# Prologue loads and splits re-ordered, two pairs of banks for the first group's projections, and another loop order, in an AdaLN Mamba2 and MoE block

## The diff under test

The input tokens are loaded first, weights in parts with semaphores of their own, small vectors on ScalarE's queue. Each engine runs the whole of group 0's first stage ahead of the loop (the loop's steps for it then start at tile 4), between the pieces of modulation and weight splitting; expert splits go to ScalarE and GpSimd, the high part of W_out to ScalarE. Group 0's projections alternate between banks `pa` and `pe_`. The gates of the first batch use `px` and `py`. The lists of steps in the loop stand in another order on SyncE, GpSimd, ScalarE, VectorE and TensorE. The core of the diff:

```diff
+        def proj_bank(x, i):
+            return pe_ if x.g == 0 and i % 2 else pa
...
+            sp.dma_start(xin[:], x_of(0)).then_inc(s_xin, 16)
...
# GpSimd, ahead of the loop
+            do(n_ve, pool, 0)
+            do(n_rstd, pool, 0)
+            do(n_lo, pool, 0)
+            do(halo, pool, 0)
+            do(n_lo, pool, 2)
+            for k in range(KT):
+                for i in range(2):
+                    cols = slice(i * EC // 2, (i + 1) * EC // 2)
+                    pool.wait_ge(ACT0.sem, ACT0.at[f"ehi{2 * k + i}"])
+                    pool.tensor_tensor(e_lo[:, k, cols], stage_e[k][:, cols], e_hi[:, k, cols].bitcast(F32),
+                                       ALU.subtract).then_inc(POOL0.sem, 1)
...
# ScalarE, ahead of the loop
+            act.wait_ge(DVE0.sem, DVE0.at["m11"])
+            act.wait_ge(s_vec, 16 * len(vectors))
...
+            do(n_h, act, 0)
+            do(n_h, act, 2)
+            do(ca0, act, 0)
+            do(ca1, act, 0)
...
+            e_first(act, 0)
+            do(si2, act, 0)
+            e_first(act, 1)
+            do(gzs, act, 0)
...
# VectorE, ahead of the loop
+            for t in range(T):
+                do(n_xn, dve, t)
+            dve.wait_ge(PE0.sem, PE0.at["mod01"])
+            modulation(dve, (0, 1))
+            do(n_hi, dve, 0)
+            split_w(dve, s_feat, slice(CX, WC))
+            do(n_hi, dve, 2)
+            split_w(dve, s_z, slice(0, CX))
+            dve.wait_ge(s_vec, 16 * len(vectors))
+            do(tA0, dve, 0)
+            do(tB0, dve, 0)
+            do(tC0, dve, 0)
...
# TensorE
-                    else:
+                    elif x.g >= 1:
                         pe.wait_ge(S["tapC"], FT * x.g + i)
+                    elif i >= 2:
+                        pe.wait_ge(S["tapC"], i - 1)
...
+            modulation(pe, ((0, 0), (1, 1)))
+            do(hT_, pe, 0)
+            do(hT_, pe, 2)
+            do(ft0, pe, 0)
+            do(ft1, pe, 0)
+            do(ft2, pe, 0)
+            loaded(pe, s_mod)
...
+            do(ft3, pe, 0)
+            pe.wait_ge(DVE0.sem, DVE0.at["m11"])
+            modulation(pe, ((2, 3), (3, 4)))
+            do(ft4, pe, 0)
+            do(ft5, pe, 0)
+            do(z_, pe, 0)
...
# the loop's list on TensorE, its first lines; the other engines' lists likewise
-                do(G_, pe, n - 7)
+                do(yoff_, pe, n - 7)
                 do(yT_, pe, n - 8)
-                do(ft2, pe, n - 4)
+                do(ft2, pe, n - 4, T)
+                do(e0, pe, n - 13)
+                do(ydiag_, pe, n - 7)
+                do(state_, pe, n - 7)
+                do(h2T_, pe, n - 10)
                 do(e1, pe, n - 13)
-                do(yoff_, pe, n - 7)
-                do(ydiag_, pe, n - 7)
-                do(h2T_, pe, n - 10)
-                do(state_, pe, n - 7)
...
-                do(ydiag_, pe, n - 4)
-                do(xT_, pe, n - 3)
-                do(e0, pe, n - 9)
+                do(G_, pe, n - 3)
```

More of the change, by code:

```diff
@@ L162, in adaln_mamba_moe @@
         ex = sb("ex", [P, 2, NP, DM])
-        s_small = sem("s_small")
-        s_proj = sem("s_proj")
+        s_c = sem("s_c")
+        s_feat = sem("s_feat")
+        s_z = sem("s_z")
+        s_mod = sem("s_mod")
+        s_wo = sem("s_wo")
+        s_vec = sem("s_vec")
         s_exp = sem("s_exp")
@@ L188, in __init__ @@
                 self.at = {step: i + 1 for i, step in enumerate(steps)}
[L190 to L196, removed]
+        POOL0 = Steps("pool_0", ["z_ident", "ident", "neghalf", "eps", "zero", "o_tri", "tri", "s0", "s1", "yeps", "bz"]
+                      + [f"elo{i}" for i in range(4)])
@@ new lines, in adaln_mamba_moe @@
+        ACT0 = Steps("act_0", ["silu_c"] + [f"ehi{i}" for i in range(4)] + [f"wohi{k}" for k in range(XT)] + ["g0", "expa"])
+        PE0 = Steps("pe_0", ["mod01", "grow", "mod23", "g0"])
+        DVE0 = Steps("dve_0", [f"m{j}{k}" for j in range(2) for k in range(KT)] + ["fhi", "flo", "zhi", "zlo"]
+                     + [f"m{j}{k}" for j in range(2, 4) for k in range(KT)] + ["sgn", "abs", "max", "grow"]
+                     + ["ghi", "glo", "wg0", "tmask", "is_lo", "bhi", "blo", "bsel", "bmix"] + [f"eb{t}" for t in range(T)]
+                     + [f"wolo{k}" for k in range(XT)] + ["a_rep"])
@@ L204, in adaln_mamba_moe @@
+        stage_m = [gz[:, 3 * k:3 * (k + 1)].rearrange("p a n -> p (a n)") for k in range(KT)]
+        stage_e = [ex[:].rearrange("p a e n -> p (a e n)"), x2[:, 0:8].rearrange("p a n -> p (a n)")]
         stage_wo = lm[:, 1].rearrange("p h n -> p (h n)").rearrange("p (k n) -> p k n", k=XT)
@@ L225, in __init__, with do @@
                 self.half = slice(self.j * P, (self.j + 1) * P)
-        def do(step, eng, n):
-            if 0 <= n < NTILE:
+        def do(step, eng, n, first=0):
+            if first <= n < NTILE:
                 step(eng, Tile(n))
+        def proj_bank(x, i):
+            return pe_ if x.g == 0 and i % 2 else pa
         def state_before(x):
@@ L242, in adaln_mamba_moe @@
         block = ctx.enter_context(nc.Block())
-        loads = {s_small: [], s_proj: [], s_exp: []}
+        loads = {s_c: [], s_feat: [], s_z: [], s_mod: [], s_wo: [], s_exp: []}
         wv = w_in.rearrange("(k p) n -> p k n", p=P)
         for k in range(KT):
[L247 to L257, removed]
+            loads[s_c].append((stage_m[k][:, 0:2 * DM], w_mod[k * P:(k + 1) * P, 0:2 * DM]))
+            loads[s_mod].append((stage_m[k][:, 2 * DM:6 * DM], w_mod[k * P:(k + 1) * P, 2 * DM:6 * DM]))
+        loads[s_feat].append((stage_w[:, :, CX:WC], wv[:, :, DI:DI + CD]))
+        loads[s_z] += [(stage_w[:, :, 0:ZH], wv[:, :, 0:ZH]),
+                       (stage_w[:, :, ZH:ZD], wv[:, :, DI + CD:]),
+                       (stage_w[:, :, ZD:CX], wv[:, :, ZH:DI])]
+        loads[s_wo].append((stage_wo, w_out.rearrange("(k p) n -> p k n", p=P)))
         loads[s_exp].append((gate_f[:], gate_w.rearrange("(k p) n -> p k n", p=P)))
@@ L261, in adaln_mamba_moe @@
                                  exp_w[:, k * P:(k + 1) * P, :].rearrange("e p n -> p e n")))
+        cond = [(cT[:, k], c_in[:, k * P:(k + 1) * P].rearrange("b p -> p b")) for k in range(KT)]
+        vectors = [(cw[:], conv_w.rearrange("(f p) k -> p f k", p=P)), (cb[:], conv_b.rearrange("(f p) -> p f", p=P))]
+        for dst, src in ((dtb_rep, dt_bias), (a_rep, a_log), (d_rep, d_skip), (gb_rep, gate_b)):
+            vectors.append((dst[:], src.rearrange("(o n) -> o n", o=1).to_broadcast([P, src.shape[0]])))
+        vectors.append((nw[:], norm_w.rearrange("(f p) -> p f", p=P)))
         bias_rows = [(t * 32 + part * NE) for t in range(T) for part in range(3)]
         def loaded(eng, s_part):
-            eng.wait_ge(s_part, 16 * len(loads[s_part]))
+            eng.wait_ge(s_part, 16 * (len(loads[s_part]) + (len(cond) if s_part is s_c else 0)))
         @block.sync
@@ L270, in x_of @@
                 return x_tok[g * GT:(g + 1) * GT].rearrange("(t p) d -> p t d", p=P)
+            sp.dma_start(xin[:], x_of(0)).then_inc(s_xin, 16)
             for s_part, pairs in loads.items():
                 for dst, src in pairs:
-                    with nc.allow_non_contiguous_dma(reason="small vectors, once"):
+                    with nc.allow_non_contiguous_dma(reason="weights, once"):
                         sp.dma_start(dst, src).then_inc(s_part, 16)
@@ L306, in _ @@
                 do(store, sp, n - 16)
-                do(load_xres, sp, n - 7)
+                do(load_L, sp, n - 5)
+                do(put_cs, sp, n - 4)
                 do(load_xres, sp, n - 6)
+                do(load_xin, sp, n + 4, T)
                 do(store, sp, n - 15)
+                do(load_L, sp, n - 4)
                 do(load_xres, sp, n - 5)
+                do(load_L, sp, n - 3)
+                do(load_xres, sp, n - 4)
+                do(load_L, sp, n - 2)
                 do(store, sp, n - 14)
                 do(store, sp, n - 13)
[L313 to L319, removed]
+                do(load_xres, sp, n - 3)
             for i, o in enumerate(s_out):
@@ L457, in _ @@
+            pool.wait_ge(s_vec, 16 * len(vectors))
+            pool.wait_ge(ACT0.sem, ACT0.at["g0"])
             for n in range(0, NTILE + 16, T):
                 do(exb_, pool, n - 14)
-                do(halo, pool, n)
+                do(rs_, pool, n - 7)
+                do(h2lo_, pool, n - 10)
+                do(x2r_, pool, n - 8)
                 do(eall_, pool, n - 14)
-                do(x2r_, pool, n - 8)
+                do(scd_, pool, n - 6)
+                do(xs_, pool, n - 6)
+                do(xd_, pool, n - 6)
+                do(y2_, pool, n - 6)
@@ L482, in _ @@
                 do(y2_, pool, n - 5)
                 do(rstd2_, pool, n - 8)
+                do(eall_, pool, n - 13)
+                do(og_, pool, n - 13)
                 do(out_, pool, n - 13)
+                do(exs_, pool, n - 12)
+                do(exb_, pool, n - 12)
```

(233 more changed lines are left out.)

363 lines of the change are left out of this document (155 added, 208 removed).

## The program it belongs to

```python
mod = (silu(c) @ w_mod).reshape(8, 6, 1, 256)          # sa, ca, ga, sb, cb, gb
ga, gb = (sign(g) * maximum(abs(g), 0.25) for g in (ga, gb))
h = layernorm(x) * (1 + ca) + sa
z, xBC, dt = split(h @ W_in)                           # 512, 768, 8 columns
xBC = silu(causal_dwconv(xBC, conv_w, 4 taps) + conv_b)
xs, B, C = split(xBC)                                  # 8 heads x 64, 128, 128
dt = softplus(dt + dt_bias)
y = ssd(xs, dt, -exp(A_log), B, C) + xs * D            # state-space scan
y = y * silu(z)
y = y * rsqrt(mean(y * y) + eps) * norm_w
x = x + ga * (y @ W_out)
h = layernorm(x) * (1 + cb) + sb
w = softmax(h @ gate_w + gate_b); w = w * (w >= 0.1); w = w / sum(w)
x = x + gb * sum_e w[:, e] * (h @ exp_w[e] + exp_b[e])  # 8 experts
```

## Baseline

| what | value |
|---|---|
| median of three | 2335.11 us |
| profiled execution's own time, its span | 2337.88, 2336.0 us |
| TensorE busy | 2211.5 us (95%) |
| VectorE, ScalarE, GpSimd busy | 75%, 74%, 69% |
| granted TensorE clock in the first slices, later | 0.6, 0.5, 0.9, 0.8, then 0.9 or more |
| a tap on VectorE, 128x512 | 745 ns, x576 |
| split of W_in on VectorE: high copy, subtraction | 1.49, 2.84 us |

### One profiled run, no edit

The page is one execution under the profiler, slowest core; times in us unless marked ns, Lnnn a source line. Parts: engine busy times, 40 slices in busy tenths (PEclk is TensorE's granted clock), DMA queues, the critical chain, the costliest instruction groups (busy, mean ns, idle before and its releaser), DMA issues. The chain is left out here.

```text
span 2336.0 us, 46074 instructions
## 1 busy us (share of the span) xinstructions
PE 2211.5 (95%) x13784; PEld 1872.4 (80%) x13784; DVE 1758.2 (75%) x4008; ACT 1728.4 (74%) x4298; POOL 1613.9 (69%) x1807
## 2 busy tenths in 40 slices
PE   2589999999999999999999999999999999999997
PEld 1468888888888888888888888888888888888875
DVE  4377787777878777888777787877778787778763
ACT  1277778777787877788777787787777878777862
POOL 1144777777777777677777767777777777676776
PEclk6598999999999999999999999999999999999999
DMA  4010112111111111111111111111111112111110
GB/s 115 30 55 28 60 60 64 52 51 64 35 62 60 65 47 55 61 39 60 63 64 47 55 49 48 60 65 56 50 61 35 62 60 65 46 56 55 35 55 19
DMA packets 82884, 126.60 MB, mean 54 GB/s; under 512 B 12656, under 2 KB 65744, under 8 KB 82640
## 3 DMA queue, kind: packets, MB, share of 16 engines
q1 hardware_dynamic: 82640, 123.66, 16.5%
HBM read 106.32 MB, written 17.30 MB: 53 GB/s over the span
## 5 line engine op out<-in xcount | busy, mean ns | idle before, releaser
L861 DVE SCALAR_TENSOR_TENSOR feat<-pa,cw,feat 128x512 f32<-128x512 f32 x576 | 429.1, 745 | 112.0 <-ACT feat L554 103.1
L1153 PE MATMUL pe<-e_hi,h_hi 128*128 128x512 f32 x1024 | 426.9, 417 | 4.0 <-ACT eacc L684 2.3
L1153 PE MATMUL pe<-e_lo,h_hi 128*128 128x512 f32 x1024 | 407.3, 398 | 0.0
L1153 PE MATMUL pe<-e_hi,h_lo 128*128 128x512 f32 x1024 | 407.2, 398 | 0.0
L623 ACT ACTIVATE lm<-lm,lndt 128x128 f32<-128x128 f32 x1024 | 325.8, 394 | 1.1
L613 ACT ACTIVATE lm<-lm,e3in 128x128 f32<-128x128 f32 x1024 | 318.4, 391 | 0.0
L1153 PEld LDWEIGHTS py<-xt,lm 128*128 128x128 f32 x2048 | 242.9, 193 | 51.8 <-DVE lm L917 32.5
L1153 PE MATMUL pa<-h_hi,w_hi 128*128 128x260 f32 x768 | 253.5, 330 | 23.1 <-DVE feat L861 17.1
L1039 DVE SCALAR_TENSOR_TENSOR eacc<-pe,wg,eacc 128x256 f32<-128x256 f32 x512 | 245.2, 479 | 33.5 <-PE pe L1153 18.3
L1153 PE MATMUL py<-xt,lm 128*128 128x64 f32 x2048 | 250.3, 276 | 17.2 <-DVE lm L917 17.2
L554 ACT ACTIVATE feat<-pa,cb,cw 128x512 f32<-128x512 f32 x192 | 149.3, 778 | 155.4 <-PE pa L1153 152.9
(11 more groups left out here) (169 smaller groups left out, 6316.2 us busy)
## 6 DMA issues: line engine op xcount, KB each, us to landing
lm<-cs_rows SPq DMA_DIRECT2D x128, 512.0 KB, 4.1
xin<-_attn_hidden_states_dram SPq DMA_DIRECT2D x32, 512.0 KB, 5.7
xres<-_attn_hidden_states_dram SPq DMA_DIRECT2D x128, 128.0 KB, 3.4
out_dram<-x SPq DMA_DIRECT2D x128, 128.0 KB, 2.0
feat<-in_L_wmod_dram SPq DMA_DIRECT2D x1, 1536.0 KB, 6.8
feat<-in_L_attn_W_in_dram SPq DMA_DIRECT2D x1, 1024.0 KB, 6.5
gz<-in_L_ffn_expert_w_dram SPq DMA_DIRECT2D x1, 1024.0 KB, 9.4
x<-in_L_ffn_expert_w_dram SPq DMA_DIRECT2D x1, 1024.0 KB, 12.0
```

Source lines behind the costliest of these rows:

```text
L861: dve.scalar_tensor_tensor(out=acc, in0=pa[:, :, 1 + j:1 + j + HT], scalar=cw[:, f, j:j + 1], in1=acc, op0=ALU.mult, op1=ALU.add).then_inc ...
L1153: return pe.matmul(o, lhsT=l, rhs=r, start=start, stop=stop, skip_group_check=True)
```

## On the chip

The edit saved 2.5% of the run time.

The changed kernel took 2276.76 us, median of four (2273.35 to 2278.68), against 2334.3 before, now a median of four too: ratio 0.9753, 95% interval 0.9736 to 0.977, so 57.5 us faster. The forecast was 2292.

What follows compares the result with a forecast made beforehand. The prediction took TensorE to bound the loop (busy 559.79 of 568 us). From 2334.3 us it took off some 41 us for the front (26 and 15) and 2 for the loop order: 2292 us, range 2266 to 2318.

Steps and rivals of the forecast that it cites:

- 41 for the front: Before the loop fills: earlier first projection (26 us) plus faster alternating projections (15 us) gain some 41 us.
- The front's early start: Group 0's first feature projection starts near 24 us instead of 50.03, a gain of 26 us.
- 16 us up to the first transpose: Start of the kernel: 13 us for the small loads, 3 for half of the modulation and its copies.
- 8 us from there to the projection: First group: 7 us from transpose to projection as before, and 1 for a split in between.
- Two pairs of banks: Group 0's projections alternate between two bank pairs: first to last takes about 33 us instead of 48.3, 15 less.
- All of the front's lead arrives at the end: After the front, all later work shifts by its gain of some 41 us.
- The loop order: Engines' loop lists: removes no work, can win at most some 28 us of waits or add new ones; 2 us gain.
- The other side: Loop: a new 1.5 us TensorE wait per group, 32 groups, costs 48 us, giving about 2342 us; slower: chance 0.05.

## Looking back

### Why the forecast held, and where its sum was off

The main cause is the front: with the new prologue and the old loop order the kernel took 2299.15 us against 2335.88, 36.7 us less. The new loop order on the old prologue took 2313.8 us, 22.1 us less. Together 58.8, and the whole change measured 57.5 (2276.76 against 2334.3). The forecast had 41 for the front and 2 for the order: the front gave 4 us less, the order 20 more, and the two misses partly cancel.

**The front's early start: right.** The forecast had the first feature projection start near 24 us; it started at 26.24 instead of 50.03. Of its sum, 16 us up to the first transpose came out as 15.3, and 8 us from there to the projection as 10.9. Part of the latter is a split that was to take 1 us: 1536 columns took VectorE 2.70 us while GpSimd did a subtraction, where 2576 columns alone had taken 2.84. In the kernel before, VectorE split all weights before it looked at the first tokens. Loading the tokens first is a needed part of it: with only their load put back behind all weights, the first projection began at 36.83 us and the kernel took 2286.88 us, 10.1 more than with the change. The other 13.2 us of the earlier start (50.03 to 36.83) stayed, so they come from the rest of the new front, where most splits now stand behind; its pieces were not tried one by one.

**Two pairs of banks: right, and to the microsecond by luck.** The forecast took 15 us for the step from 48.3 us between first and last projection to about 33. With one pair put back alone, the kernel took 2292.21 us, 15.4 more. But the stretch itself shrank further than to 33, to 28.5 us (26.24 to 54.70), and with one pair put back it was 47.1: the second pair gave 18.6 us there, and 3 of them didn't reach the end. The clock has a part in the short stretch: the 260-column matmuls of the first two projections took 0.42 us each, those of the next ones, from 32.49 us on, 0.28. Before, they took 0.42 in nearly all of the front, where the granted clock was 0.50, the lower of its two levels (1.2 GHz), in most stretches of 10 us between 20 and 120 us. After, the trace gives it as 1.00 up to 50 us, for the first two projections too, which doesn't fit their 0.42 us.

**All of the front's lead arrives at the end: nearly.** The forecast shifted all later work by 41 us. With the new front alone, the last token projection began 42.3 us earlier, but the first group's decay sums left only 37.3 us earlier, and 36.7 reached the time (in the changed kernel 43.6 and 38.5). In between, TensorE waits 6.03 us (6.59 in the changed kernel) for the second group's normalised tokens, because VectorE is late: it does the remaining splits there, and some of its steps are held up by the expert splits now on GpSimd. The forecast had put those splits into GpSimd's idle time at no cost. The trace shows this; no run took it apart. The timeline of the changed kernel around one such step:

```profile
48.43 2.34 POOL L478 TENSOR_TENSOR e_lo<-ex,e_hi 128x1024 fp32r<-128x1024 f32 x1 [1.59 <-ACT e_hi L746]
48.53 2.78 DVE L1123 SCALAR_TENSOR_TENSOR grow<-lm 8x512 f32<-8x512 f32 x1
```

The same VectorE step took 0.68 us before. It starts 0.1 us after GpSimd's subtraction and ends 0.54 us after that ends (51.31 against 50.77): it waited for nearly all of it. Another, the mix of the expert biases, took 2.48 us instead of 0.48 beside the next subtraction, and the four products behind it 3.13 instead of 1.14: together some 6 us, about the length of TensorE's wait.

**The loop order: the term that was mis-sized.** The forecast put 2 us of gain on it and said it could win at most the 28 us or so of TensorE's recorded waits. It won 22.1 us by itself. It stayed under the bound by luck, since only a part of the gain came out of those waits. The reading behind the 2 us was poor, for two reasons.

First, much of what a late input costs stands in the recorded busy time and not in the waits. Over seven usual groups each, the kernel before and the kernel after:

```profile
367.72:846.56 478.84, 471.75 (x3007) 402.17 (x3006) 378.11 (x869) 376.98 (x939) 353.42 (x392) 1.00 0.17 55
```

```profile
1004.94:1479.08 474.14, 469.15 (x3009) 402.29 (x3008) 394.17 (x869) 358.46 (x927) 344.15 (x393) 1.00 0.17 56
```

The columns are window, length, then busy us and instructions of TensorE's matmuls, weight loads, VectorE, ScalarE and GpSimd, then clock. Seven groups became 4.7 us shorter. Idle time of TensorE fell from 7.09 us (478.84 less 471.75) to 4.99, 2.1 us; the other 2.6 us left its busy time, at the same number of matmuls. By shape, with times and mean ns, before:

```profile
L1153 PE MATMUL pe<-e_hi,h_hi 128*128 128x512 f32 x224 | 92.5, 413 | 0.0
L1153 PE MATMUL pa<-h_hi,w_hi 128*128 128x260 f32 x168 | 54.6, 325 | 0.0
L1153 PE MATMUL py<-xt,lm 128*128 128x64 f32 x448 | 54.4, 274 | 3.6 <-DVE lm L917 3.6
L1153 PE MATMUL pa<-w_hi,h_hi 128*128 128x264 f32 x56 | 19.3, 344 | 0.0
L1153 PE MATMUL pd<-g_hl,h_hi 128*128 128x16 f32 x56 | 14.6, 285 | 0.0
```

And after:

```profile
L1257 PE MATMUL pe<-e_hi,h_hi 128*128 128x512 f32 x225 | 98.6, 438 | 0.0
L1257 PE MATMUL py<-xt,lm 128*128 128x64 f32 x448 | 53.2, 272 | 0.0
L1257 PE MATMUL pa<-h_hi,w_hi 128*128 128x260 f32 x168 | 50.1, 298 | 3.4 <-DVE feat L879 3.4
L1257 PE MATMUL pa<-w_hi,h_hi 128*128 128x264 f32 x56 | 16.6, 296 | 0.0
L1257 PE MATMUL pd<-g_hl,h_hi 128*128 128x16 f32 x56 | 11.8, 235 | 0.0
```

These shapes hold the first matmul of a step; the shapes that only stand inside a step keep theirs (395 ns before, 396 and 395 after for the other two expert shapes). In the timelines of these stretches the first matmul of a feature projection took 0.45 us on average before and 0.34 after, and the others of its shape 0.28 both times. The two projections' shapes lost 4.5 and 2.7 us, the gates' 2.8, the expert one gained 6.1, the other shapes changed by less than 1.5 each: the order trades small delays at the starts of steps, and the net is a gain. Scaled up from seven groups to 31, that is an estimated 9 us out of idle time and 12 out of busy time. It is no single wait. Moving the masked decay product alone to an earlier place in the old VectorE list removed TensorE's 14.7 us behind it, but 19.7 us then stood behind the gated output, and the kernel took 2341.29 us against 2336.04, no faster. Which of the moved steps make the gain stays open.

Second, the old loop order had stretches at a lower granted clock in mid-run that the new one did not have. Of the kernel before:

```profile
880.00:900.00 20.00, 20.00 (x112) 16.42 (x111) 16.09 (x41) 15.04 (x35) 11.49 (x12) 0.91 0.05 15
1430.00:1450.00 20.00, 20.00 (x112) 16.26 (x111) 16.11 (x41) 14.99 (x37) 11.41 (x12) 0.91 0.05 14
1980.00:2000.00 20.00, 20.00 (x114) 16.34 (x113) 15.81 (x38) 14.99 (x36) 11.40 (x12) 0.91 0.03 9
```

And two microseconds out of the first of them:

```profile
892.00:894.00 2.00, 2.00 (x6) 1.51 (x6) 0.86 (x2) 0.05 (x1) 0.00 (x0) 0.50 0.00 0
```

Such a group took 70.3 us (916.88 less 846.56) where its neighbours took 68.4, so three of them cost 5.7 us, about a quarter of what the order gained. The four traces with the new order, on the old front or the new one, had none between 250 and 2140 us; the three with the old order all had them. With the 9 and 12 us above that makes some 27, more than the 22.1 measured; on the old front the new order gave 3.0 us back first, since the first group's decay sums left later (110.14 us against 107.15).

**The other side did not come.** The strongest way to a slower kernel was one new wait of 1.5 us per group; the longest recorded wait of TensorE between 200 and 2140 us was 0.7 us.

### What to carry to other kernels

Ask of a prologue what the first stage of the loop really needs, load and split that first, and let the other engines do the rest while the loop fills, and look whether they hold up the busy one; of 42.3 us won up to the last projection of the first group, 36.7 reached the end here. Give a first stage the banks that later stages don't use yet. In a tuned loop on in-order engines, don't count on the repair of one wait: look where it is handed to, and judge an order by the length of a group, not by the recorded waits.

### What was not expected of the hardware

GpSimd can hold up VectorE for nearly a whole instruction: a VectorE step of 0.68 us took 2.78 us when it started behind a GpSimd subtraction of 2.34 us. The Trainium skill says in SBUF — State Buffer, SBUF: two separate sides, that the two engines share a pair of ports as an exclusive lock, held for the whole instruction by whichever starts first, and that a VectorE operation with two inputs in SBUF needs it against a GpSimd operation that reads SBUF. This step has two inputs there, the subtraction reads there, and the trace agrees.

With TensorE recorded busy for the full 20 us before it and all through it (870 to 900 us), the granted clock still fell to its lower level of 1.2 GHz: 0.50 from 892 to 894 us, a mean of 0.91 over 20 us. It did so three times, about 550 us from one to the next (about 890, 1440 and 1990 us). With the old order on the new front the same came at about 300, 850 and 1400 us; with the old front and the masked decay product moved, at 890, 1440 and 1990 us again and at 340 and 1720 us besides, so 550 us is no fixed distance. No trace of the new order had it between 250 and 2140 us; what in the order brings it about was not found.
